# Eight-core sequence of four layers: queries and keys of the last attention projected already turned

## The chip, the cores and the metric

The kernel runs on the 8 cores of one Trainium2 chip, four on each of two dies. Every core has a TensorE (PE, matmuls and transposes; its weight loads, PEld, overlap them), a VectorE (DVE), a ScalarE (ACT), a GpSimd (POOL) and a SyncE (SP) that here only starts DMAs. The metric is the device time in microseconds of the slowest core, median of the runs.

## The reference

`x` is (2, 512, 128). Four layers follow each other: a graph attention over the first 20 tokens with label biases from an integer adjacency; an attention over windows of 128 tokens with a GELU feed-forward; a diagonal complex state space layer (S5) with a GELU feed-forward; and a full attention with a SwiGLU feed-forward, each modulated from one conditioning vector per batch. The last attention, cut to what the change touches (16 heads of 8 channels):

```python
q, k, v = jnp.split(x @ w_qkv + b_qkv, 3, axis=-1)
q = _rope(q.reshape(B, T, n_head, hd))      # o0 = x0*cos - x1*sin, o1 = x1*cos + x0*sin on neighbouring channels
k = _rope(k.reshape(B, T, n_head, hd))
attn = softmax(einsum('bhqd,bhkd->bhqk', q, k) / sqrt(hd))
out = einsum('bhqk,bhkd->bhqd', attn, v)
```

## The kernel before

Each core computes one tile of 128 output tokens of one batch. It carries all 512 tokens of the batch through the layers up to the last attention's keys and values (four tiles of 128, `NT = 4`, worked on in two halves of two tiles, `G = 2`, `NB = 2`), and only its own tile, which stands first, from the last queries on. There is no exchange between cores. Tokens lie on partitions in `X` and `xn`; `hT` is the normalised, modulated input turned to channels on partitions, made by PE transposes (`norm_turn`) and an ACT evacuation with scale and shift (`norm_evac`).

The program is written out by hand for every engine: each engine has one list of instructions in a fixed order, and semaphores join them. PSUM has eight banks of 512 float32 columns. On PE the function `claim(eng, k, name, value)` guards a bank: it waits for the semaphore that the bank's previous claim named, and leaves its own name and value for the next one. `keep_warm(k, n)` puts `n` matmuls of zeros (512 columns, bfloat16) into a bank, after the wait for that bank's last claim. They fill gaps and compute nothing.

The state space layer, as PE sees it: input projection `bbT` of both halves, `dg` times `hT` for the direct term (banks 6 and 7), `modulations_of_time()` (line 442: claims bank 1 under the name `modd_t`, eight records of one column), `keep_warm(0, 6)`, then for each half a wait for `rotout` and the output projection `xr` by `cg` (semaphore `y_mm`), `keep_warm(0, 9)`, and the feed-forward `mlp(1, ...)`. On DVE: rotation in, scans, `rotate_out(0)`, a last scan, `rotate_out(1)`, then

```python
modulation_read_of_time()      # waits modd_mm, writes modd, posts modd_t
eng.wait_ge(sem("ld_w3"), 16)
dve.tensor_reduce(lane3[:, :], ...)
residual_norm(2, ("y_mm", 0), 6, True)
```

ACT has nothing between `norm_evac(2, 1)` and the feed-forward's first `hT`.

The last attention: the projection gives tokens on partitions. For the first half it computes queries and keys of the core's own tile and keys of the second tile (384 columns), for the second half keys alone (256). Biases come in as a matmul of `row0` (one row of ones) ahead of it. DVE multiplies by the cosine table, and channel pairs crosswise by the signed sine table (`l3_rope_parts`, three products), adds the two (`l3_rope`) into an order in which head group and lane stand apart; PE transposes the tiles (`l3_qkT`, line 662); ACT evacuates the keys (`kT3`, line 976) and DVE makes four masked copies of the queries (`qm3`, times `lane3`). The scores of the first four heads wait for `kT3` of both halves and for `qm3`.

Of the kernel before, what the change touches and what calls it, by code (L numbers as in the profile page):

```python
# [17 lines left out]
ALU = mybir.AluOpType  # L18
# [3 lines left out]
P = 128  # L22
# [48 lines left out]
def build_program(nc, wf, w0, wm, w1, w2, w3, rows, xt_in, xtok_in, adj_in, out, q_scr, k_scr):  # L71
    with ExitStack() as ctx:
# [19 lines left out]
        def W(name):  # L92
            return packed[name]
# [7 lines left out]
        def carve(place, shape, dt=F32):  # L101
            n = 1
            for k in shape[1:]:
                n *= k
            words = n // 2 if dt is BF16 else n
            v = place[0][0:shape[0], place[1]:place[1] + words]
            place[1] += words
            if dt is not F32:
                v = v.bitcast(dt)
            names = "abcd"[:len(shape) - 1]  # L110
            if len(names) > 1:
                v = v.rearrange(f"p ({' '.join(names)}) -> p {' '.join(names)}", **dict(zip(names, shape[1:])))
            return v
# [72 lines left out]


        window[1] = 0
        qk3, ra3, rb3 = (carve(window, [P, S3, P]) for n in range(3))
        p3 = carve(window, [P, NP3, NT, P])  # L190
        v3 = carve(early, [P, NT, H3, PAD])
        qm3 = carve(early, [P, G3, P])
        identb, onesb = sb("identb", [P, P], BF16), sb("onesb", [P, P], BF16)
# [2 lines left out]
        ms3, mt3 = sb("ms3", [P, NG3, P], BF16), sb("mt3", [P, NG3, P], BF16)  # L196
        o3 = sb("o3", [P, H3, D3])
        gT3, sg3 = carve(early, [P, 4, P]), carve(early, [P, 4, P])
        kT3 = kT1

        PP = [ctx.enter_context(nc.psum_tensor(f"pp{j}", [P, 2, 512], F32)) for j in range(4)]

        def bank(k):
            return PP[k // 2][:, k % 2, :]
# [4 lines left out]

        QK_BANK, V_BANK = (6, 0), (7, 1)  # L210

        def qk_pieces(layer, b):

            at, pieces = 0, []
            for i in range(b * NB, (b + 1) * NB):
                lo = P if layer == 3 and i else 0
                pieces.append((i, slice(at, at + 2 * P - lo), slice(lo, 2 * P)))
                at += 2 * P - lo
            return pieces

        def turned1(w, j):

# [18 lines left out]
        def btiles(b):  # L241
            return slice(b * NB, (b + 1) * NB)

        def slots3(b):

            return slice(0, 1 + NB) if b == 0 else slice(1 + NB, S3)

        def lane(h):

            return slice(LANE * (h % G3), LANE * (h % G3) + LANE)  # L250
# [8 lines left out]
        VALUE3 = (1, 1, 1, 6)  # L259
        TOKEN3, OT3_BANK = (7, 2), 0  # L260

        Q3_BANK, K3_BANK = 5, (2, 3)


        QH_BANK = (2, 3, 6, 7)
# [32 lines left out]
        def claim(eng, k, name, value):  # L298
            if k in freed:
                eng.wait_ge(sem(freed[k][0]), freed[k][1])  # L300
            freed[k] = (name, value)

        @block.tensor
        def _(eng):
            def mm(o, l, r, start=True, stop=True):
                return pe.matmul(o, l, r, start=start, stop=stop)  # L306
# [207 lines left out]
            def qk_bias(layer, b, wt):  # L514

                if wt == 0:
                    claim(eng, QK_BANK[b], *(("rope_t3", 3 * (b + 1)) if layer == 3 else ("rope_t", 3 * (b + 1))))
                i, cols, of = qk_pieces(layer, b)[wt]
                mm(bank(QK_BANK[b])[:, cols], row0[:, :], W(f"rqkv{layer}")[:, of], i == b * NB, False)

            def qk_biases(layer, b):

                for wt in range(NB):
                    qk_bias(layer, b, wt)

            def queries_and_keys(layer, b):
                eng.wait_ge(sem("hT"), (G * 4 if layer == 3 else 0) + b + 1)
                for i, cols, of in qk_pieces(layer, b):
                    last = mm(bank(QK_BANK[b])[:, cols], hT[:, tile_cols(i)], W(f"wqkv{layer}")[:, of], False, i % NB == NB - 1)
                last.then_inc(sem("qk_mm"), 1)  # L530

            def values(layer, b):
                m = G if layer == 3 else 0
                claim(eng, V_BANK[b], "vv", m + b + 1)
                for wt in range(NB):
                    last = mm(bank(V_BANK[b])[:, tile_cols(wt)], hT[:, tile_cols(b * NB + wt)], W(f"wqkv{layer}")[:, 2 * P:3 * P])
# [5 lines left out]
            qk_bias(1, 0, 0)  # L542
            norm_turn(0, 0)
            qk_bias(1, 0, 1)
            queries_and_keys(1, 0)
            values(1, 0)
            gates()
            qk_biases(1, 1)
            norm_turn(0, 1)
            l1_qkT(0)  # L550
            queries_and_keys(1, 1)
            values(1, 1)
            modulations(1)

# [91 lines left out]
                for wt in range(NB):  # L646
                    mm(bank(6 + b)[:, tile_cols(wt)], hT[:, tile_cols(b * NB + wt)], dg[:, :], wt == 0, False)
            modulations_of_time()
            keep_warm(0, 6)
            for b in range(G):  # L650
                eng.wait_ge(sem("rotout"), b + 1)
                for wt in range(NB):
# [4 lines left out]
            mlp(1, W("wff1_2"))  # L657


            def l3_qkT(b):  # L660
                def turn(o, j):
                    return pe.transpose(o, qk3[:, j, :], ident)

                eng.wait_ge(sem("rope3"), b + 1)
                if b == 0:
                    claim(eng, Q3_BANK, "qm3", 1)
                    turn(bank(Q3_BANK)[:, 0:P], 0).then_inc(sem("qT3_mm"), 1)
                claim(eng, K3_BANK[b], "kT3", b + 1)
                for wt in range(NB):
                    last = turn(bank(K3_BANK[b])[:, tile_cols(wt)], 1 + b * NB + wt)  # L670
                last.then_inc(sem("kT3_mm"), 1)

            eng.wait_ge(sem("ld_w3"), 16)
            qk_biases(3, 0)
            norm_turn(4, 0)
            keep_warm(3, 4)
            queries_and_keys(3, 0)
            values(3, 0)
            norm_turn(4, 1)
            qk_biases(3, 1)  # L680
            queries_and_keys(3, 1)
            l3_qkT(0)
            values(3, 1)
            keep_warm(6, 3)
            l3_qkT(1)
            keep_warm(0, 2)

            def l3_scores(h):

                claim(eng, h % G3, "max3", h + 1)  # L690
                if h < G3:
                    eng.wait_ge(sem("kT3"), G)
                    eng.wait_ge(sem("qm3"), 1)
                else:
                    eng.wait_ge(sem("max3"), h - G3 + 1)

# [122 lines left out]
        def _(eng):  # L819
# [86 lines left out]
            def values_evac(layer, b):  # L906

                v, m, h = (v3, G, H3) if layer == 3 else (v1, 0, H1)
                eng.wait_ge(sem("v_mm"), m + b + 1)
                act.copy(v[:, btiles(b), :, 0:P // h], bank(V_BANK[b])[:, 0:TG].rearrange("p (t h c) -> p t h c", t=NB, h=h))\  # L910
                   .then_inc(sem("vv"), 1)

            norm_evac(0, 0)
# [252 lines left out]
        def _(eng):  # L1166
# [390 lines left out]
            norm_factors_of_time()  # L1557


            def l3_rope_parts(b):  # L1560
                s = slots3(b)
                n = (s.stop - s.start) * D3
                eng.wait_ge(sem("ld_w3"), 16)
                eng.wait_ge(sem("qk_mm"), G + b + 1)
                v = bank(QK_BANK[b])[:, 0:n * H3].rearrange("p (r h) -> p r h", h=H3)
                r1, r2 = (x[:, s, :].rearrange("p w (r h) -> p (w r) h", h=H3) for x in (ra3, rb3))
                cos, sin = (W(x)[:, s.start * D3:s.stop * D3] for x in ("cos3", "sin3"))
                tt(r1, v, cos.unsqueeze(2).to_broadcast([P, n, H3]), ALU.mult).then_inc(sem("rope_t3"), 1)
                for e in range(2):
                    tt(r2[:, e:n:2, :], v[:, 1 - e:n:2, :], sin[:, e:n:2].unsqueeze(2).to_broadcast([P, n // 2, H3]),  # L1570
                       ALU.mult).then_inc(sem("rope_t3"), 1)

            def l3_rope(b):
                s = slots3(b)
                eng.wait_ge(sem("rope_t3"), 3 * (b + 1))
                a, b2 = (x[:, s, :].rearrange("p w (r g) -> p w g r", g=G3) for x in (ra3, rb3))
                tt(qk3[:, s, :].rearrange("p w (g r) -> p w g r", g=G3), a, b2, ALU.add).then_inc(sem("rope3"), 1)

            def l3_queries():
                eng.wait_ge(sem("qT3_mm"), 1)  # L1580
                eng.wait_ge(sem("lane3"), 1)
                tt(qm3[:, :, :], bank(Q3_BANK)[:, 0:P].unsqueeze(1).to_broadcast([P, G3, P]),
                   lane3[:, :].unsqueeze(2).to_broadcast([P, G3, P]), ALU.mult).then_inc(sem("qm3"), 1)

            residual_norm(3, ("down_mm", G), 6, False)
            l3_rope_parts(0)
            l3_rope(0)
            l3_rope_parts(1)
            l3_rope(1)
            l3_queries()  # L1590

            def l3_maximum(h):
                eng.wait_ge(sem("s3_mm"), h + 1)
# [191 lines left out]
```

## Time and profile before

| | |
|---|---|
| runs, median (lowest to highest) | 132.53 us (132.31 to 132.85) |
| the profiled execution | 133.06 us, span of its slowest core 131.2 us |
| spans of the eight cores | 129.5 to 131.2 us |
| PE, DVE, ACT, POOL busy | 119.9, 90.8, 60.7, 38.9 us |
| granted TensorE clock | 1.000 on every core |

Times in the views are counted from the first instruction of core 3, the slowest. A busy PE includes the zero matmuls. Float32 matmuls show as two records each, transposes as one.

### The profile page before, as it was taken

Reading aid. Unit: us, or ns where it says so; the run is one execution under the profiler, and the core shown is the slowest. Engines: PE = TensorE matmul, PEld = TensorE weight load, DVE = VectorE, ACT = ScalarE, POOL = GpSimd, SP = SyncE. Lnnn points to the kernel's source line nnn. Section 1 sums busy time; section 2 is a strip of 40 time slices with the busy share of each in tenths; the row PEclk is TensorE's granted clock in tenths of the full one; section 3 lists DMA queues with packets and bytes.
Section 4 is the critical chain, followed back from the end, with each engine's and each line's share of the span. In section 5 each row is a group of like instructions: output and inputs, shape, how many; then the busy total and the mean of one; then the engine's idle time right before and its main releaser. Section 6 shows DMA issues by size and latency. Waiting matters only on the chain.

```text
span 131.2 us, 2733 instructions; the slowest of 8 cores (129.5 to 131.2 us)
## 1 busy us (share of the span) xinstructions
PE 119.9 (91%) x1009; PEld 84.2 (64%) x1009; DVE 90.8 (69%) x249; ACT 60.7 (46%) x125; POOL 38.9 (30%) x77
## 2 busy tenths in 40 slices
PE   6997999999889799899998998899899999986892
PEld 2245889997656356667795484479674577764381
DVE  0379699987989999766788689562585978504322
ACT  4219015644885768573741300192126047486150
POOL 1053146852027599402712200440410111100110
PEclk9999999999999999999999999999999999999999
DMA  2999999910000000000000000000000000000000
GB/s 52 230 226 333 316 253 335 329 44 0 0 7 0 0 0 0 0 5 0 2 0 0 2 5 0 0 0 0 0 5 0 0 5 0 5 0 5 0 0 20
DMA packets 2536, 7.15 MB, mean 55 GB/s; under 512 B 236, under 2 KB 1500, under 8 KB 2268
## 3 DMA queue, kind: packets, MB, share of 16 engines
q1 hardware_dynamic: 2380, 6.72, 17.6%
q10 hardware_dynamic: 144, 0.27, 0.7%
q8 instruction: 8, 0.13, 0.4%
q14 instruction: 4, 0.03, 0.1%
HBM read 6.92 MB, written 0.07 MB: 53 GB/s over the span
## 4 chain that ended last, share of the span: by engine, by line
PE 68%; DVE 17%; ACT 5%; issue 4%; DMA 3%; POOL 1%; POOLq 0%; DVEq 0%
PE pp L306 58%; DVE window L1168 4%; DMA wf_sb<-wf 3%; DVE early L1168 3%; PE pp L478 2%; PE pp L385 2%; PE pp L572 1%; DVE early L1532 1%; DVE xn L1174 1%; DVE bsum L1168 1%; ACT early L826 1%; POOL rstd L1012 1%; ACT early L903 1%; PE pp L511 1%; DVE mx L1484 1%
## 5 line engine op out<-in xcount | busy, mean ns | idle before, releaser
L306 PE MATMUL pp<-zeros 128*128 128x512 bf16 (+1 forms) x89 | 22.9, 403 | 1.5 <-POOL zeros L1014 1.0
L1012 POOL TENSOR_TENSOR rstd<-var,mhalf 128x2 f32<-128x2 f32 (+1 forms) x11 | 7.7, 701 | 47.3 <-DVE var L1174 47.3
L826 ACT ACTIVATE hT<-pp,shf,scl 128x256 f32<-128x256 f32 (+1 forms) x11 | 6.1, 555 | 25.9 <-PE pp L478 25.9
L306 PEld LDWEIGHTS pp<-zeros 128*128 128x128 bf16 (+1 forms) x89 | 8.3, 102 | 8.6 <-issue 2.8
L1594 DVE TENSOR_REDUCE nm<-pp 128x1 f32<-128x512 f32 x16 | 10.1, 683 | 3.0 <-PE pp L306 3.0
L990 ACT ACTIVATE window<-pp 128x512 f32<-128x512 f32 x16 | 8.5, 598 | 4.7 <-PE pp L306 4.7
L306 PE MATMUL pp<-hT,w_sb 128*128 128x256 f32 (+1 forms) x48 | 9.9, 353 | 0.0
L306 PE MATMUL pp<-kT,early 32*128 32x128 f32 (+1 forms) x80 | 8.9, 355 | 0.1
L306 PEld LDWEIGHTS pp<-hT,w_sb 128*128 128x128 f32 x48 | 7.5, 190 | 2.3 <-ACT hT L826 1.8
L306 PE MATMUL pp<-early,qT 128*128 128x512 f32 x16 | 7.7, 602 | 0.7 <-ACT early L903 0.7
L892 ACT ACTIVATE gT<-pp,w_sb 128x256 f32<-128x256 f32 x16 | 7.1, 473 | 1.6 <-PE pp L306 1.6
L306 PEld LDWEIGHTS pp<-wff2g,gT 128*128 128x128 f32 x64 | 7.5, 192 | 0.1
L306 PE MATMUL pp<-wff2g,gT 128*128 128x128 f32 x64 | 7.5, 275 | 0.0
L1168 DVE TENSOR_TENSOR X<-pp,Xb 128x256 f32<-128x256 f32 (+1 forms) x8 | 3.1, 390 | 6.2 <-PE pp L306 6.1
L306 PE MATMUL pp<-early,kT 32*128 32x128 f32 x128 | 7.0, 275 | 0.1
L1012 POOL TENSOR_TENSOR early<-early,mx 128x640 f32<-128x640 f32 x4 | 5.1, 1272 | 6.0 <-DVE mx L1306 6.0
L306 PEld LDWEIGHTS pp<-early,kT 32*128 32x128 f32 x128 | 6.3, 186 | 0.7 <-DVE nm L1594 0.3
L306 PEld LDWEIGHTS pp<-kT,early 32*128 32x128 f32 x80 | 5.9, 185 | 1.3 <-issue 1.0
L306 PE MATMUL pp<-vblk,early 120*128 120x144 f32 (+1 forms) x48 | 6.4, 288 | 0.0
L306 PE MATMUL pp<-w_sb,hT 128*128 128x128 f32 (+1 forms) x32 | 5.9, 322 | 0.5 <-ACT hT L826 0.5
L306 PEld LDWEIGHTS pp<-vblk,early 120*128 120x128 f32 (+1 forms) x48 | 6.0, 189 | 0.3 <-DVE early L1168 0.2
L853 ACT ACTIVATE early<-early 128x640 f32<-128x640 f32 x4 | 3.0, 738 | 6.8 <-POOL early L1012 6.8
(230 smaller groups left out, 262.3 us busy)
## 6 DMA issues: line engine op xcount, KB each, us to landing
wm_sb<-wm SPq DMA_DIRECT2D x1, 1290.0 KB, 11.2
w_sb<-w SPq DMA_DIRECT2D x1, 1078.5 KB, 17.8
rw_sb<-rows SPq DMA_DIRECT2D x1, 832.0 KB, 13.4
w_sb<-w SPq DMA_DIRECT2D x1, 790.5 KB, 14.9
early<-adj SPq DMA_DIRECT2D x2, 384.0 KB
w_sb<-w SPq DMA_DIRECT2D x1, 706.0 KB, 18.7
w_sb<-w SPq DMA_DIRECT2D x1, 311.0 KB, 6.3
xT<-xt ACTq DMA_DIRECT2D x1, 266.0 KB, 4.0
```

The source lines that it names most:

```text
L306: return pe.matmul(o, l, r, start=start, stop=stop)
L385: last = pe.transpose(PP[TURN0[g]][0:n, t, c * P:(c + 1) * P], w0p[:, g, t, c * RC:c * RC + n], ident)
L478: last = pe.transpose(bank(4 + b)[:, tile_cols(w)], xn[:, b * NB + w, :], ident)
L511: last = pe.transpose(bank(6 + j)[:, tile_cols(wt)], qk[:, b * NB + wt, j * P:(j + 1) * P], ident)
L572: last = pe.transpose(PP[TURN1[w]][:, h // 4, tile_cols(h % 4)], p1[:, w % 2, h, :], ident)
L826: return act.activation(o, i, ACT.Identity, bias=bias, scale=scale)
L853: act.activation(w0p[:, g, :, :], w0p[:, g, :, :], ACT.Exp).then_inc(sem("exp0"), 1)
L892: act.activation(gT[:, c, half(b)], bank(k % 4)[:, 0:TG], ACT.Gelu_apprx_tanh, bias=bias[:, c:c + 1])\
L990: act.activation(p3[:, n % NP3, :, :].rearrange("p k q -> p (k q)"), bank(ST3_BANK[n]), ACT.Exp, scale=float(D3) ** -0.5).then_inc(sem("ex ...
L1012: return pool.tensor_tensor(o, a, b, op)
L1168: return dve.tensor_tensor(o, a, b, op)
L1594: dve.tensor_reduce(nm3[:, h:h + 1], bank(h % G3), X_AXIS, ALU.max, negate=True).then_inc(sem("max3"), 1)
```

## The change

The last attention's queries and keys come out of the projection turned (channels on partitions), twice: once with the weights in the wanted channel order, once with channel pairs exchanged (`wqk3`, and `bqk3` for the biases). DVE then needs one product with a turned table `tab3` (cosine beside signed sine) and one sum for each of queries, first keys and second keys (the second keys' product in two parts, from two banks). The transposes `l3_qkT` and ACT's evacuations of the keys go away; the four masked copies of the queries move from one DVE product to four ACT copies scaled by a column of `lane3`. The values of the second half go to bank 4.

The weight copies and tables are made on chip, on ACT after `norm_evac(2, 1)`: two copies widen the tables to `wide3`, six make `wqk3` and `bqk3`, and two evacuate `tab3` from banks 0 and 1, where PE has transposed `wide3` (eight transposes, four to a bank) between `modulations_of_time()` and the zero matmuls, which now go to bank 3. The helper functions of the first attention's projection lose their `layer` argument and issue what they did. DVE's order in the state space layer is unchanged.

```diff
 
         window[1] = 0
-        qk3, ra3, rb3 = (carve(window, [P, S3, P]) for n in range(3))
         p3 = carve(window, [P, NP3, NT, P])
+        wide3 = carve(window, [P, 2, NT, P])
...
+        tab3 = carve(early, [P, G, 2, TG])
+        wqk3, bqk3 = (carve(early, [P, 2, 2, P]) for n in range(2))
+        qab3, kab3 = carve(early, [P, 2, P]), carve(early, [P, G, 2, TG])
+        q3 = carve(early, [P, P])
...
-        Q3_BANK, K3_BANK = 5, (2, 3)
+        Q3_BANK, K3_BANK, V3_BANK, TABLE_BANK = 2, ((6, 6), (0, 1)), (7, 4), (0, 1)
...
@@ -646,7 +642,14 @@
                 for wt in range(NB):
                     mm(bank(6 + b)[:, tile_cols(wt)], hT[:, tile_cols(b * NB + wt)], dg[:, :], wt == 0, False)
             modulations_of_time()
-            keep_warm(0, 6)
+            for b in range(G):
+                claim(eng, TABLE_BANK[b], "tab3", b + 1)
+                eng.wait_ge(sem("wide3"), 2)
+                for j in range(2):
+                    for wt in range(NB):
+                        last = pe.transpose(bank(TABLE_BANK[b])[:, tile_cols(j * NB + wt)], wide3[:, j, b * NB + wt, :], ident)
+                last.then_inc(sem("tab3_mm"), 1)
+            keep_warm(3, 6)
             for b in range(G):
                 eng.wait_ge(sem("rotout"), b + 1)
...
-            def l3_qkT(b):
-                def turn(o, j):
-                    return pe.transpose(o, qk3[:, j, :], ident)
-
-                eng.wait_ge(sem("rope3"), b + 1)
+            def l3_biases(b):
+
                 if b == 0:
-                    claim(eng, Q3_BANK, "qm3", 1)
-                    turn(bank(Q3_BANK)[:, 0:P], 0).then_inc(sem("qT3_mm"), 1)
-                claim(eng, K3_BANK[b], "kT3", b + 1)
-                for wt in range(NB):
-                    last = turn(bank(K3_BANK[b])[:, tile_cols(wt)], 1 + b * NB + wt)
-                last.then_inc(sem("kT3_mm"), 1)
-
-            eng.wait_ge(sem("ld_w3"), 16)
-            qk_biases(3, 0)
+                    claim(eng, Q3_BANK, "rope_t3", 1)
+                    for v in range(2):
+                        mm(bank(Q3_BANK)[:, tile_cols(v)], bqk3[:, v, 0, :], row0[:, :], v == 0, False)
+                for v in range(2):
+                    if b or v == 0:
+                        claim(eng, K3_BANK[b][v], "rope_t3", (2, 3 + v)[b])
+                    mm(bank(K3_BANK[b][v])[:, half(v)].rearrange("p (a q) -> p a q", q=P), bqk3[:, v, 1, :],
+                       row0[:, :].unsqueeze(1).to_broadcast([P, NB, P]), b == 1 or v == 0, False)
+
+            def l3_queries():
+
+                eng.wait_ge(sem("hT"), G * 4 + 1)
+                for v in range(2):
+                    last = mm(bank(Q3_BANK)[:, tile_cols(v)], wqk3[:, v, 0, :], hT[:, 0:P], False, v == 1)
+                last.then_inc(sem("q3_mm"), 1)
+
+            def l3_all_keys(b):
+
+                eng.wait_ge(sem("hT"), G * 4 + b + 1)
+                for v in range(2):
+                    mm(bank(K3_BANK[b][v])[:, half(v)], wqk3[:, v, 1, :], hT[:, half(b)], False, b == 1 or v == 1).then_inc(sem("k3_mm"), 1)
+
+            eng.wait_ge(sem("qk3_w"), 6)
+            l3_biases(0)
             norm_turn(4, 0)
             keep_warm(3, 4)
-            queries_and_keys(3, 0)
+            l3_queries()
+            l3_all_keys(0)
             values(3, 0)
             norm_turn(4, 1)
-            qk_biases(3, 1)
-            queries_and_keys(3, 1)
-            l3_qkT(0)
+            l3_biases(1)
+            l3_all_keys(1)
             values(3, 1)
-            keep_warm(6, 3)
-            l3_qkT(1)
-            keep_warm(0, 2)
+            keep_warm(3, 3)
...
             for b in range(G):
                 norm_evac(2, b)
+            eng.wait_ge(sem("ld_w3"), 16)
+            for j, name in enumerate(("cos3", "sin3")):
+                act.copy(wide3[:, j, :, :].rearrange("p w (g d e) -> p w g d e", g=G3, e=G3),
+                         W(name)[:, D3:].rearrange("p (w d) -> p w d", d=D3).unsqueeze(2).unsqueeze(4).to_broadcast([P, NT, G3, D3, G3]))                   .then_inc(sem("wide3"), 1)
+
+            for o, i in ((wqk3, W("wqkv3")[:, 0:2 * P]), (bqk3, W("rqkv3"))):
+                act.copy(o[:, 0, :, :].rearrange("p j (g r) -> p j g r", g=G3), i.rearrange("p (j r g) -> p j g r", j=2, g=G3))\
+                   .then_inc(sem("qk3_w"), 1)
+                for n in range(2):
+                    act.copy(o[:, 1, :, :].rearrange("p j (g d n e) -> p n j g d e", g=G3, n=2, e=G3)[:, n],
+                             i.rearrange("p (j d n e g) -> p n j g d e", j=2, n=2, e=G3, g=G3)[:, 1 - n]).then_inc(sem("qk3_w"), 1)
+            for b in range(G):
+                eng.wait_ge(sem("tab3_mm"), b + 1)
+                act.copy(tab3[:, b, :, :].rearrange("p j q -> p (j q)"), bank(TABLE_BANK[b])).then_inc(sem("tab3"), 1)
             mlp_act(1, W("bff1_2"))
 
 
             norm_evac(4, 0)
             eng.wait_ge(sem("ones_v"), 4)
             norm_evac(4, 1)
+            eng.wait_ge(sem("q3"), 1)
+            eng.wait_ge(sem("lane3"), 1)
+            for e in range(G3):
+                act.activation(qm3[:, e, :], q3[:, :], ACT.Copy, scale=lane3[:, e:e + 1]).then_inc(sem("qm3"), 1)
             values_evac(3, 0)
-            for b in range(G):
-                eng.wait_ge(sem("kT3_mm"), b + 1)
-                act.copy(kT3[:, half(b)], bank(K3_BANK[b])[:, 0:TG]).then_inc(sem("kT3"), 1)
             values_evac(3, 1)
...
-            def l3_rope_parts(b):
-                s = slots3(b)
-                n = (s.stop - s.start) * D3
-                eng.wait_ge(sem("ld_w3"), 16)
-                eng.wait_ge(sem("qk_mm"), G + b + 1)
-                v = bank(QK_BANK[b])[:, 0:n * H3].rearrange("p (r h) -> p r h", h=H3)
-                r1, r2 = (x[:, s, :].rearrange("p w (r h) -> p (w r) h", h=H3) for x in (ra3, rb3))
-                cos, sin = (W(x)[:, s.start * D3:s.stop * D3] for x in ("cos3", "sin3"))
-                tt(r1, v, cos.unsqueeze(2).to_broadcast([P, n, H3]), ALU.mult).then_inc(sem("rope_t3"), 1)
-                for e in range(2):
-                    tt(r2[:, e:n:2, :], v[:, 1 - e:n:2, :], sin[:, e:n:2].unsqueeze(2).to_broadcast([P, n // 2, H3]),
+            def l3_queries():
+
+                eng.wait_ge(sem("tab3"), 1)
+                eng.wait_ge(sem("q3_mm"), 1)
+                tt(qab3[:, :, :], bank(Q3_BANK)[:, 0:2 * P].rearrange("p (v q) -> p v q", v=2), tab3[:, 0, :, 0:P], ALU.mult)\
+                    .then_inc(sem("rope_t3"), 1)
+                eng.wait_ge(sem("rope_t3"), 1)
+                tt(q3[:, :], qab3[:, 0, :], qab3[:, 1, :], ALU.add).then_inc(sem("q3"), 1)
+
+            def l3_all_keys(b):
+
+                eng.wait_ge(sem("tab3"), b + 1)
+                if b == 0:
+                    eng.wait_ge(sem("k3_mm"), 2)
+                    tt(kab3[:, 0, :, :].rearrange("p v q -> p (v q)"), bank(K3_BANK[0][0]), tab3[:, 0, :, :].rearrange("p v q -> p (v q)"),
                        ALU.mult).then_inc(sem("rope_t3"), 1)
-
-            def l3_rope(b):
-                s = slots3(b)
-                eng.wait_ge(sem("rope_t3"), 3 * (b + 1))
-                a, b2 = (x[:, s, :].rearrange("p w (r g) -> p w g r", g=G3) for x in (ra3, rb3))
-                tt(qk3[:, s, :].rearrange("p w (g r) -> p w g r", g=G3), a, b2, ALU.add).then_inc(sem("rope3"), 1)
-
-            def l3_queries():
-                eng.wait_ge(sem("qT3_mm"), 1)
-                eng.wait_ge(sem("lane3"), 1)
-                tt(qm3[:, :, :], bank(Q3_BANK)[:, 0:P].unsqueeze(1).to_broadcast([P, G3, P]),
-                   lane3[:, :].unsqueeze(2).to_broadcast([P, G3, P]), ALU.mult).then_inc(sem("qm3"), 1)
+                else:
+                    for v in range(2):
+                        eng.wait_ge(sem("k3_mm"), 3 + v)
+                        tt(kab3[:, 1, v, :], bank(K3_BANK[1][v])[:, half(v)], tab3[:, 1, v, :], ALU.mult).then_inc(sem("rope_t3"), 1)
+                eng.wait_ge(sem("rope_t3"), 4 if b else 2)
+                tt(kT3[:, half(b)], kab3[:, b, 0, :], kab3[:, b, 1, :], ALU.add).then_inc(sem("kT3"), 1)
 
             residual_norm(3, ("down_mm", G), 6, False)
-            l3_rope_parts(0)
-            l3_rope(0)
-            l3_rope_parts(1)
-            l3_rope(1)
             l3_queries()
+            l3_all_keys(0)
+            l3_all_keys(1)
 
```

## Rows read from the trace of the kernel before

**Rows 1.** The page: busy time, and granted clock in forty slices.
```profile
PE 119.9 (91%) x1009; PEld 84.2 (64%) x1009; DVE 90.8 (69%) x249; ACT 60.7 (46%) x125; POOL 38.9 (30%) x77
...
PEclk9999999999999999999999999999999999999999
```

**Rows 2.** The chain that ended last: start us, us, what.
```profile
99.38 0.38 PE pp L662 x2
...
100.27 4.68 PE pp L306 x26
```

**Rows 3.** Timeline of PE, 76 to 84: start, us, instruction, idle before.
```profile
76.35 1.05 PE L306 MATMUL pp<-dg,hT 128*128 128x128 f32 x8
...
78.06 1.46 PE L306 MATMUL pp<-zeros 128*128 128x512 bf16 x6
79.85 1.57 PE L306 MATMUL pp<-cg,early 128*128 128x128 f32 x8 [0.34 <-DVE early L1168]
81.26 2.10 PE L306 MATMUL pp<-zeros 128*128 128x512 bf16 x9
83.70 0.41 PE L478 MATMUL pp<-w_sb,xn 128*128 128x128 f32 x2 [0.34 <-DVE xn L1174]
```

**Rows 4.** Timeline of DVE, 80 to 83.
```profile
80.23 0.42 DVE L1168 TENSOR_TENSOR early<-early,eri 128x256 f32<-128x256 f32 x1
80.57 0.15 DVE L1168 TENSOR_TENSOR modd<-pp,wm_sb 128x4 f32<-128x4 f32 x1
...
80.73 0.41 DVE L1168 TENSOR_TENSOR X<-pp,X 128x256 f32<-128x256 f32 x1
...
82.06 0.42 DVE L1168 TENSOR_TENSOR X<-pp,X 128x256 f32<-128x256 f32 x1
```

**Rows 5.** Timeline of PE, 92 to 96.
```profile
92.46 0.82 PE L306 MATMUL pp<-rw_sb,row 128*128 128x256 f32 x4
93.62 0.41 PE L478 MATMUL pp<-w_sb,xn 128*128 128x128 f32 x2 [0.35 <-DVE xn L1174]
93.87 1.02 PE L306 MATMUL pp<-zeros 128*128 128x512 bf16 x4
94.73 1.32 PE L306 MATMUL pp<-w_sb,hT 128*128 128x256 f32 x8
95.89 0.38 PE L478 MATMUL pp<-w_sb,xn 128*128 128x128 f32 x2
```

**Rows 6.** Timeline of DVE, 94 to 100.
```profile
94.90 0.48 DVE L1174 TENSOR_SCALAR xn<-X,rstd 128x128 f32<-128x128 f32 x2 [0.80 <-POOL rstd L1012]
95.71 1.09 DVE L1168 TENSOR_TENSOR window<-pp,w_sb 128x384 f32<-128x384 f32 x3 [0.33 <-PE pp L306]
...
99.19 0.68 DVE L1168 TENSOR_TENSOR early<-pp,lane 128x512 f32<-128x512 f32 x1
```

**Rows 7.** Timeline of ACT, 84 to 100.
```profile
84.15 0.57 ACT L826 ACTIVATE hT<-pp,shf,scl 128x256 f32<-128x256 f32 x1 [8.88 <-PE pp L478]
...
96.36 0.56 ACT L826 ACTIVATE hT<-pp,shf,scl 128x256 f32<-128x256 f32 x1 [1.73 <-PE pp L478]
...
99.80 0.37 ACT L976 COPY kT<-pp 128x256 f32<-128x256 f32 x1 [1.10 <-PE pp L662]
```

**Rows 8.** Timeline of PE, two runs elsewhere that give prices.
```profile
38.50 0.66 PE L511 MATMUL pp<-w_sb,window 128*128 128x128 f32 x4
...
86.24 2.81 PE L306 MATMUL pp<-hT,w_sb 128*128 128x256 f32 x12
```

**Rows 9.** ACT groups by form: busy us, mean ns, idle before.
```profile
L990 ACT ACTIVATE window<-pp 128x512 f32<-128x512 f32 x16 | 8.5, 598 | 4.7 <-PE pp L306 4.7
...
L903 ACT ACTIVATE early<-pp,w_sb 128x128 f32<-128x128 f32 x4 | 1.2, 388 | 0.0
```

**Rows 10.** Timeline of PE, its opening.
```profile
1.00 3.60 PE L306 MATMUL pp<-zeros 128*128 128x512 bf16 x8 [1.00 <-POOL zeros L1014]
```

**Rows 11.** What PE waited for: us in total, times, longest.
```profile
PE pp L751 <- DVE os L1614: 0.8, 1, 0.8
```

More of the change, by code:

```diff
@@ L210, in build_program, with qk_pieces @@
         QK_BANK, V_BANK = (6, 0), (7, 1)
[L212 to L219, printed above, removed]
+        def qk_pieces(b):
+            return [(b * NB + wt, slice(wt * 2 * P, (wt + 1) * 2 * P), slice(0, 2 * P)) for wt in range(NB)]
         def turned1(w, j):
@@ L242, in btiles @@
             return slice(b * NB, (b + 1) * NB)
-        def slots3(b):
-            return slice(0, 1 + NB) if b == 0 else slice(1 + NB, S3)
         def lane(h):
@@ L512, in l1_qkT, with qk_bias, qk_biases, queries_and_keys @@
                     last.then_inc(sem("qkT_mm"), 1)
-            def qk_bias(layer, b, wt):
+            def qk_bias(b, wt):
                 if wt == 0:
[L517 to L521, printed above, removed]
+                    claim(eng, QK_BANK[b], "rope_t", 3 * (b + 1))
+                i, cols, of = qk_pieces(b)[wt]
+                mm(bank(QK_BANK[b])[:, cols], row0[:, :], W("rqkv1")[:, of], i == b * NB, False)
+            def qk_biases(b):
                 for wt in range(NB):
[L524 to L529, printed above, removed]
+                    qk_bias(b, wt)
+            def queries_and_keys(b):
+                eng.wait_ge(sem("hT"), b + 1)
+                for i, cols, of in qk_pieces(b):
+                    last = mm(bank(QK_BANK[b])[:, cols], hT[:, tile_cols(i)], W("wqkv1")[:, of], False, i % NB == NB - 1)
                 last.then_inc(sem("qk_mm"), 1)
@@ L533, in values @@
                 m = G if layer == 3 else 0
-                claim(eng, V_BANK[b], "vv", m + b + 1)
+                k = (V3_BANK if layer == 3 else V_BANK)[b]
+                claim(eng, k, "vv", m + b + 1)
                 for wt in range(NB):
-                    last = mm(bank(V_BANK[b])[:, tile_cols(wt)], hT[:, tile_cols(b * NB + wt)], W(f"wqkv{layer}")[:, 2 * P:3 * P])
+                    last = mm(bank(k)[:, tile_cols(wt)], hT[:, tile_cols(b * NB + wt)], W(f"wqkv{layer}")[:, 2 * P:3 * P])
                 last.then_inc(sem("v_mm"), 1)
@@ L541, in _ @@
             eng.wait_ge(sem("row0"), 2)
-            qk_bias(1, 0, 0)
+            qk_bias(0, 0)
             norm_turn(0, 0)
-            qk_bias(1, 0, 1)
-            queries_and_keys(1, 0)
+            qk_bias(0, 1)
+            queries_and_keys(0)
             values(1, 0)
             gates()
-            qk_biases(1, 1)
+            qk_biases(1)
             norm_turn(0, 1)
             l1_qkT(0)
-            queries_and_keys(1, 1)
+            queries_and_keys(1)
             values(1, 1)
@@ L692, in l3_scores @@
                     eng.wait_ge(sem("kT3"), G)
-                    eng.wait_ge(sem("qm3"), 1)
+                    eng.wait_ge(sem("qm3"), G3)
                 else:
@@ L909, in values_evac @@
                 eng.wait_ge(sem("v_mm"), m + b + 1)
-                act.copy(v[:, btiles(b), :, 0:P // h], bank(V_BANK[b])[:, 0:TG].rearrange("p (t h c) -> p t h c", t=NB, h=h))\
+                act.copy(v[:, btiles(b), :, 0:P // h], bank((V3_BANK if layer == 3 else V_BANK)[b])[:, 0:TG].rearrange("p (t h c) -> p t h c", t=NB, h=h))\
                    .then_inc(sem("vv"), 1)
```

## The prediction

> **What bounds the kernel now.** I read the page first. PE is busy for 119.9 of 131.2 us and its granted clock is full in all forty slices [rows 1]; but part of that is matmuls of zeros that only fill gaps, so busy time is no bound here, and the question is which wait ends last in the two stages touched. The chain of waits in order of time answers: through the state space scan it runs over DVE, then over PE through the second feed-forward block, and at the edit it goes turned keys (`l3_qkT`, line 662), then the first scores at 100.27 us [rows 2]. So anything that moves the start of the first scores moves the end by as much, and so does anything that delays the scan's output projection, since the chain passes there too.
>
> The timelines of the two stages give the rest. First, PE between 76 and 84 us: modulations of time, six zero matmuls, then at 79.85 us the output projection (`xr` by `cg`) [rows 3]. Beside it, DVE: second rotation, the read of `modd` (80.57 to 80.72), and at once, at 80.73, the residual sum that reads the projection [rows 4]. DVE is never held there: PE's projection of the first half is done before DVE gets to it. Second, PE, DVE and ACT between 92 and 100.3 us [rows 5, 6, 7].
>
> **How I price PE.** A run of matmuls takes a step each plus one tail. Zero matmuls: 6 take 1.46, 9 take 2.10 [rows 3]; step (2.10 - 1.46) / 3 = 0.213 us, tail 1.46 - 6 x 0.213 = 0.18. A float32 matmul shows as two records: four with 128 columns (8 records) take 1.05 [rows 3], so (1.05 - 0.18) / 4 = 0.22 each; six with 256 columns take 2.81 [rows 8], so 0.44 each. Four transposes take 0.66 [rows 8]: (0.66 - 0.18) / 4 = 0.12 each.
>
> **Part 1: the wait brought into the state space stage.** ACT is idle there for 8.88 us before 84.15 [rows 7], that is from 75.27. It gains two copies of 512 elements (0.60 each, as the 512-element row), six copies of 128 or 256 elements (at most 0.39 each) and, after PE, two evacuations of 512 (0.60) [rows 9]. Copies: 1.2 + 6 x 0.39 = 3.5 us, over at 78.8. This hides under the scan; uncovered it and the two evacuations would cost up to 4.7 us. PE needs `wide3` at 78.06, ready at about 76.5. Should the broadcast reads cost twice the row, 77.7 still does.
>
> PE gains eight transposes. The first four (bank 0, long free) run at 78.06 to 78.54. The other four go to bank 1, and the claim of bank 1 finds the claim that `modulations_of_time` made just before it: it waits for `modd_t`. That is posted by `modulation_read_of_time` on DVE, which the program puts behind both rotations: 80.72 [rows 4]. PE takes its queue in order, and behind the waiting transposes stand the six zero matmuls and the output projection, for which DVE waits next. There is no deadlock, only delay:
> - wait over at 80.72 + 0.07 = 80.79
> - four transposes 4 x 0.12 = 0.48: 81.27
> - six zero matmuls 6 x 0.213 = 1.28: 82.55
> - projection of the first half 2 x 0.22 + tail 0.18: 83.17, DVE's sum starts at 83.21
>
> DVE's sum started at 80.73, so **+2.48 us**. The second half of the projection ends 0.44 later, before DVE asks for it 1.33 us on [rows 4]. The nine zero matmuls behind it end at 82.55 + 0.88 + 9 x 0.213 = 85.3, and the transposes of the normalised tiles come 2.97 us after DVE's sum (80.73 to 83.70 [rows 3, 4]), at 86.18: they cover nothing and cost nothing. Bounds: if zero matmuls issued faster under a backlog the part is not below 2.2; if semaphores took 0.1 more at each of three hops, 2.8.
>
> The Trainium skill says (PSUM — Partial Sum Buffer, Engine vs sequencer instructions) that on TensorE a weight load may overlap matmuls in flight, but matmuls start and complete in program order. No row here has a blocked matmul overtaken; by that rule nothing behind the bank-1 transposes can slip past, which is what the sum above takes as given.
>
> **Part 2: the last attention.** All times now relative to before, to be shifted by 2.48 at the end.
> - Biases: 2 matmuls of 128 columns and 2 of 256, 0.44 + 0.88 = 1.32, for 384 columns in 0.65 (0.82 with the tail [rows 5]). They start at 92.46, so PE is free at 93.78; the normalised tile was taken at 93.62. **+0.16**, and after the transposes and four zero matmuls the first projection starts at 94.89, before 94.73 [rows 5].
> - Queries, keys, values of the first half: 0.44 + 0.88 + 0.44 = 1.76 us against 1.1: PE turns to the second normalised half at 96.65, before 95.89 [rows 5]. Nothing of that is hidden by DVE: this half is ready at 94.90 + 0.48 = 95.38 [rows 6].
> - ACT's second `hT`: turned tile 96.65, 0.47 later ACT starts as now (95.89 to 96.36 [rows 5, 7]), 97.12 to 97.68. PE's second biases, 0.88, run from 96.90 to 97.78 and cover that.
> - Second keys: two matmuls of 256 columns, the first visible at 97.78 + 0.44 + 0.18 = 98.40, the second at 98.84. DVE: the second product 98.88 to 99.29, then the sum, 0.42, to 99.75 [rows 4]. The first half's product of 512 (0.68, as the 512 row [rows 6]) and sum end at about 97.6, and the query's product and sum (0.41 + 0.3) before 96.3: hidden.
> - The masked queries: four ACT copies scaled by a column, 0.39 each at most [rows 9], from 97.7 to 99.2, hidden by the keys by 0.5.
> - PE: values 0.44 and three zero matmuls end at 98.66 + 0.44 + 0.64 = 99.74. First scores at about 99.8.
>
> Gone are the chain's pieces on the other side: products and sums of 384 and 256 elements on DVE (1.09 for the first three [rows 6]), five transposes, two ACT evacuations of keys, the last ending at 99.80 + 0.37 = 100.17 [rows 7], and the 512-element mask product (0.68 [rows 6]). First scores were at 100.27 [rows 2]: **-0.47 us**. Bounds: PE alone cannot be free before 99.75, so the gain is not above 0.55; if strided or bank-switching costs add 0.1 at each of five hops, it is nil.
>
> **Sum.** 2.48 - 0.47 = +2.01. The profiled execution took 133.06 us (span 131.2): 135.07. It lies 0.53 above the median of the runs, 132.53, so 134.54 for the median, of which I give 134.5. What is behind the first scores is paced as before. A difference under 0.5% (0.66 us) can hardly be told from none in this kernel.
>
> **The rivals.**
> 1. *The clock falls* (chance 0.13). PE's longest wait after the first microsecond is 0.8 us now [rows 11], and the granted clock stays full [rows 1]. After the change PE stands still from 78.7 to 80.8, 2.1 us, and what surrounds that is one-column matmuls and transposes. If the clock dropped, the price is that of the opening: 8 zero matmuls in 3.60 us, 0.43 a step [rows 10], twice the 0.213 (the page gives the full clock there too; the row's step is my estimate for the lower of the two levels, 1.2 against 2.4 GHz). The 2.2 us from 80.8 to the projection double, +2.2, and if the feed-forward's first half is slow as well, up to 2.5 more: 136.7 to 139.2. For it: the gap is nearly three times any now. Against: it is short, and dense zero matmuls follow at once. The rule of the Trainium skill (TensorE: Matmul & The Clock Gate, Part 1: The HAM clock gate, and Part 4: PE-mode transpose) is that a monitor sets the clock by how busy the array has lately been, and that transposes do not count as busy; it speaks for this rival. Whether it holds here no trace of before shows.
> 2. *The claim does not hold PE* (0.08): were `modd_t` posted before PE reaches bank 1, eight transposes would end at 79.02, zero matmuls at 80.30, the projection at 80.92, DVE's sum would start at 80.96, +0.23, and the whole be -0.24: 132.3, no measurable change. For it: only a DVE order other than the one in the program. The other side of my forecast is decided here: the delay must be below 1.13 (0.47 + 0.66) for the kernel not to be slower; that needs `modd_t` before 80.72 - (2.48 - 1.13) = 79.37, where it is at 80.72 [rows 4].
> 3. *Stall as forecast, no gain in part 2* (0.12): product, sum and ACT copies cost more than the nearest rows, scores at or after the present distance: +2.5 to +3, 135.0 to 135.5.
> 4. *Stall as forecast and gain as forecast*: 0.65, own range 133.9 to 135.0. The last 0.02: faster by something in the masked queries or table load that I don't see.
>
> The range goes from 133.6 to 136.8 and leaves rival 2 and most of rival 1 out. Slower by over 0.5%: cases 1, 3, 4, 0.90; within 0.5%: 0.08; faster: 0.02.
>
> **What the profile would show.** PE: four transposes at 78.06, then a gap of about 2.1 us ended by DVE's `modd`; four more at 80.8; projection at 82.6. DVE: an idle time of about 2.5 us before the sum at 83.2 that was not there. ACT: copies from 75.3 to under 79. From the `xn` transposes on, all shifted by 2.5 until 96.1; second `hT` about 0.75 later still; first scores 6.0 to 6.2 us after the transpose of the first half (now 6.65). Granted clock 1.00 throughout. The prediction is wrong if that gap is missing, if ACT's copies outlast 80.8 (then ACT, not DVE, holds PE), or if the gap costs clock.

## The result, and the profile after

The changed kernel takes 136.35 us (median of 4 runs; before 132.61, 4 runs), ratio 1.0273, 95% interval 1.0251 to 1.0296: +3.7 us, slower. Forecast were 134.5, with a range of 133.6 to 136.8. Single executions that the chip disturbs, with any kernel, are left out of all ratios here. The profiled execution took 136.25 us, span 134.4.

Four of the eight cores, each with its span and mean granted clock:

```profile
core 2: 133.7 us, clock 0.987
core 3: 132.5 us, clock 1.000
core 4: 133.7 us, clock 0.987
core 5: 134.4 us, clock 0.987
```

Seven of eight cores have 0.987; core 3 alone has 1.000, as all had before. That gives a comparison inside one execution: the same program with and without the loss of clock. First PE on core 3, the rows that answer to [rows 3] (start, us, instruction, idle before):

```profile
76.46 0.95 PE L301 MATMUL pp<-tpe,wm_sb 128*128 128x1 f32 x8
77.27 0.63 PE L650 MATMUL pp<-w_sb,window 128*128 128x128 f32 x4
79.99 0.66 PE L650 MATMUL pp<-w_sb,window 128*128 128x128 f32 x4 [2.09 <-DVE modd L1196]
80.49 1.46 PE L301 MATMUL pp<-zeros 128*128 128x512 bf16 x6
81.78 1.05 PE L301 MATMUL pp<-cg,early 128*128 128x128 f32 x8
82.67 2.11 PE L301 MATMUL pp<-zeros 128*128 128x512 bf16 x9
```

The standstill of 2.09 us is there, ended by DVE's `modd`; then transposes, six zero matmuls, projection, in that order. The same on core 5, the slowest:

```profile
77.66 0.63 PE L650 MATMUL pp<-w_sb,window 128*128 128x128 f32 x4
80.39 1.11 PE L650 MATMUL pp<-w_sb,window 128*128 128x128 f32 x4 [2.10 <-DVE modd L1196]
81.30 2.56 PE L301 MATMUL pp<-zeros 128*128 128x512 bf16 x6
83.69 1.05 PE L301 MATMUL pp<-cg,early 128*128 128x128 f32 x8
84.58 2.11 PE L301 MATMUL pp<-zeros 128*128 128x512 bf16 x9
```

The standstill is as long, but the second four transposes take 1.11 us against 0.66, the six zero matmuls 2.56 against 1.46; the projection is at full speed again. PE alone on core 5 in four stretches (us, PE busy, granted clock, DMA share, GB/s):

```profile
77.00:80.30 3.30, 1.29 (x13) 0.97 0.02 5
80.30:81.30 1.00, 0.91 (x5) 0.50 0.00 0
81.30:83.40 2.10, 2.10 (x6) 0.50 0.00 0
83.70:87.00 3.30, 2.99 (x18) 1.00 0.00 0
```

On this core the granted clock is 0.50, the lower of the two levels (1.2 GHz), from the end of the standstill on, and from 83.7 us it is full again. On core 4 the standstill ended at 80.02 us, and the clock fell only about 1.1 us later, while PE worked without a pause:

```profile
80.10:81.00 0.90, 0.90 (x7) 1.00 0.00 0
81.20:82.20 1.00, 1.00 (x4) 0.50 0.00 0
```

DVE, core 3 and then core 5, answering to [rows 4]:

```profile
79.79 0.15 DVE L1196 TENSOR_TENSOR modd<-pp,wm_sb 128x4 f32<-128x4 f32 x1
...
82.43 0.42 DVE L1196 TENSOR_TENSOR X<-pp,X 128x256 f32<-128x256 f32 x1 [2.40 <-PE pp L301]
```

```profile
80.18 0.15 DVE L1196 TENSOR_TENSOR modd<-pp,wm_sb 128x4 f32<-128x4 f32 x1
...
84.33 0.42 DVE L1196 TENSOR_TENSOR X<-pp,X 128x256 f32<-128x256 f32 x1 [3.92 <-PE pp L301]
```

Cores start at different moments, so I measure from the start of the `modd` read, which nothing of the change delays: it comes 5.86 to 5.88 us after ACT's second `hT` of that stage on every core of every kernel here. Before, the residual sum came 0.16 after it on every core; now 2.64 on core 3 and 3.79 to 4.31 on the others. The first scores came 19.70 after it; now 21.82 on core 3 and 22.98 to 23.50 on the others. So the stall is 2.48 us and the low clock 1.2 to 1.7 more; from the first scores to the last instruction it is 30.9 us on every core, as before (30.9 to 31.0).

Last, the attention on core 3, answering to [rows 5]:

```profile
95.48 0.38 PE L473 MATMUL pp<-w_sb,xn 128*128 128x128 f32 x2
95.70 1.02 PE L301 MATMUL pp<-zeros 128*128 128x512 bf16 x4
96.56 1.53 PE L301 MATMUL pp<-hT,early 128*128 128x128 f32 x8
97.93 0.61 PE L301 MATMUL pp<-w_sb,hT 128*128 128x128 f32 x4
98.37 0.38 PE L473 MATMUL pp<-w_sb,xn 128*128 128x128 f32 x2
98.59 1.03 PE L301 MATMUL pp<-row,early 128*128 128x256 f32 x4
99.46 1.13 PE L301 MATMUL pp<-hT,early 128*128 128x256 f32 x4
100.43 0.61 PE L301 MATMUL pp<-w_sb,hT 128*128 128x128 f32 x4
100.87 0.81 PE L301 MATMUL pp<-zeros 128*128 128x512 bf16 x3
101.61 1.47 PE L301 MATMUL pp<-kT,early 32*128 32x512 f32 x8
```

PE never waits between the transposes of the first half and the first scores: 6.13 us of work end to end, 6.65 before. On DVE the last sum of the keys ends at 101.51, a tenth ahead of the scores; ACT's masked queries are done earlier (on core 5 at 102.48, scores at 103.52).

### The profile page after: what moved, and what is told of

It is laid out like the page before. It is cut to its first block, busy times and chain, and to the rows that moved or that the text cites. A ratio compares the mean times of both kernels' runs of the same rounds, so it can differ in the third digit from the quotient of the medians.

```text
span 134.4 us, 2762 instructions; the slowest of 8 cores (132.5 to 134.4 us)
## 1 busy us (share of the span) xinstructions
PE 122.1 (91%) x1018; PEld 86.4 (64%) x1018; DVE 89.9 (67%) x247; ACT 65.8 (49%) x137; POOL 39.6 (29%) x77
## 4 chain that ended last, share of the span: by engine, by line
PE 74%; DVE 14%; ACT 5%; issue 3%; POOL 1%; POOLq 0%; DVEq 0%; ACTq 0%
PE pp L301 64%; DVE early L1196 3%; DVE window L1196 2%; PE pp L473 2%; PE pp L380 2%; PE pp L568 1%; DVE early L1560 1%; DVE bsum L1196 1%; ACT early L839 1%; POOL rstd L1040 1%; ACT early L916 1%; DVE xn L1202 1%; PE pp L506 1%; DVE mx L1512 1%; PE pp L650 1%
## 5 line engine op out<-in xcount | busy, mean ns | idle before, releaser
L301 PE MATMUL pp<-zeros 128*128 128x512 bf16 (+1 forms) x87 | 23.4, 417 | 1.5 <-POOL zeros L1042 1.0
L1040 POOL TENSOR_TENSOR early<-kT,w_sb 128x512 f32<-128x512 f32 x4 | 4.6, 1164 | 4.8 <-ACT kT L911 4.4
```

Source lines behind the costliest of these rows:

```text
L1040: return pool.tensor_tensor(o, a, b, op)
```

## The experiments

In the table: ratio to the kernel before with its interval, and from the profile the time from the `modd` read to DVE's sum and to the first scores, on cores whose clock stayed full through the scan and on those where it fell.

| kernel | ratio (95%) | sum after `modd` | scores after `modd` | cores whose clock fell in the scan |
|---|---|---|---|---|
| before | 1 | 0.16 | 19.70 | 0 of 8 |
| changed | 1.0273 (1.0251 to 1.0296) | 2.64; fell: 3.79 to 4.31 | 21.82; fell: 22.98 to 23.50 | 7 |
| e1, tables in bank 5 | 0.9979 (0.9963 to 0.9995) | 0.33 | 19.51 | 0 |
| e2, gap filled with zero matmuls | 1.0163 (1.0135 to 1.0190) | 2.65 | 21.83 | 0 |
| e3, before with the wait alone | 1.0246 (1.0220 to 1.0272) | fell: 2.78 to 3.60 | fell: 22.41 to 23.16 | 8 |
| e4, values late | 0.9952 (0.9929 to 0.9976) | 0.16 | 18.90 | 0 |
| e5, gap filled with transposes | 1.0135 (1.0074 to 1.0195) | 2.64 | 21.83 | 0 |
| e6, no zero matmuls behind | 1.0126 (1.0028 to 1.0224) | 1.34; fell: 1.35 to 2.22 | 20.53; fell: 21.24 to 21.40, one 22.45 | 7 |
| e7, first part alone | 1.0313 (1.0229 to 1.0396) | 2.64; fell: 3.99 to 4.32 | 22.18; fell: 23.53 to 23.87 | 6 |
| e8, biases split | 0.9923 (0.9888 to 0.9959) | 0.16 | 18.78 | 0 |

Beside e5 to e8, two executions of the kernel before that count in the ratios (134.05 and 134.25 us) had one core with a clock of 0.987. They pull these four ratios down a little: by the medians (134.83 and 131.86 us against 132.69) e5 is at 1.016 and e8 at 0.994.

The theory: the claim of bank 1 holds PE; the stall delays the chain by 2.5 us; standing still also costs the clock; and the attention by itself gains. The rivals: the new work on ScalarE and PE costs by itself, or the clock falls for another reason.

**e1: the second tables into bank 5.**

```diff
-        ... V3_BANK, TABLE_BANK = 2, ((6, 6), (0, 1)), (7, 4), (0, 1)
+        ... V3_BANK, TABLE_BANK = 2, ((6, 6), (0, 1)), (7, 4), (0, 5)
```

> The changed kernel with the second half of the tables turned into bank 5 instead of bank 1; nothing else differs. Theory (PE is held by the claim of bank 1, and the clock falls because of the standstill): no wait for the read of modd, granted clock 1.000 on every core, DVE's residual sum after the scan 0.2 to 0.3 us later than before, first scores 6.1 us after the transpose of the first half (6.65 before): 132.2 to 132.5, ratio 0.997 to 1.000. Rival (the eight transposes, the copies on ScalarE and their traffic cost the time by themselves): over 134, ratio over 1.01.

Measured 132.39 us (before beside it 132.67), ratio 0.9979. PE on core 3:

```profile
76.85 0.95 PE L301 MATMUL pp<-tpe,wm_sb 128*128 128x1 f32 x8
77.66 1.07 PE L650 MATMUL pp<-w_sb,window 128*128 128x128 f32 x8
78.57 1.46 PE L301 MATMUL pp<-zeros 128*128 128x512 bf16 x6
79.86 1.16 PE L301 MATMUL pp<-cg,early 128*128 128x128 f32 x8
```

Eight transposes in one run and nothing waits. One bank number carries the whole loss, 3.7 us and the sign. All of the copies, tables and transposes are still there, so they cost next to nothing: DVE's sum is 0.17 late.

**e2: the standstill filled with zero matmuls.**

```diff
             for b in range(G):
+                if b:
+                    keep_warm(3, 10)
                 claim(eng, TABLE_BANK[b], "tab3", b + 1)
```

> The changed kernel with ten zero matmuls into bank 3 between the two halves of the table transposes; the wait for bank 1 stays. They take 10 x 0.213 = 2.1 us, the length of the standstill. Theory (wait and clock are two costs, and the standstill is what takes the clock): granted clock 1.000 on every core, DVE's sum 2.5 us late as on the one core of the changed kernel whose clock stayed, ratio 1.015 (134.6). Rival (the clock falls for another reason, as the ScalarE copies or the one-column matmuls): clock 0.987 on most cores and the ratio of the changed kernel, 1.027.

Measured 134.8 us, ratio 1.0163, no core's clock below full through the scan, sum 2.65 and scores 21.83 after `modd`: what core 3 of the changed kernel shows. (The profiled execution took 139.88 us because core 5 was late before the scan; from `modd` on it shows the same distances as the others.) The wait costs the same with the clock held, and the clock is the difference from 1.0163 to 1.0273, 1.5 us.

**e3: the wait alone in the kernel before.**

```diff
             modulations_of_time()
+            eng.wait_ge(sem("modd_t"), 1)
             keep_warm(0, 6)
```

> The kernel before with one wait more: PE waits for the read of modd between the modulations of time and the six zero matmuls; no tables, no copies, no new attention. PE stands still from about 78.2 to 80.8, 2.6 us against the 2.1 of the changed kernel. Theory: DVE's sum comes 80.79 + 1.28 + 0.62 - 80.69 = 2.0 us late at full clock, and the clock falls as in the changed kernel, 1.3 to 1.9 us more: 135.9 to 136.5, ratio 1.025 to 1.030. Rival (transposes or the copies are needed for the clock to fall): clock 1.000, ratio 1.015.

Measured 135.9 us, ratio 1.0246, just under the 1.025 to 1.030 that was expected; clock 0.987 on all eight cores. PE on core 7:

```profile
76.57 0.95 PE L306 MATMUL pp<-tpe,wm_sb 128*128 128x1 f32 x8
80.12 2.74 PE L306 MATMUL pp<-zeros 128*128 128x512 bf16 x6 [2.59 <-DVE modd L1169]
82.65 1.26 PE L306 MATMUL pp<-cg,early 128*128 128x128 f32 x8
```

One wait, without tables, copies or another attention, takes the clock. The cores differ in how much of the path met the low clock (no core kept it, so its price at this place has no comparison inside the run): scores 22.41 after `modd` where the sum came 2.8 after it, 23.16 where it came 3.6.

**e5: the standstill filled with transposes.**

```diff
             for b in range(G):
+                if b:
+                    eng.wait_ge(sem(freed[3][0]), freed[3][1])
+                    for i in range(18):
+                        pe.transpose(bank(3)[:, tile_cols(i % 4)], wide3[:, i % 2, i % 4, :], ident)
                 claim(eng, TABLE_BANK[b], "tab3", b + 1)
```

> The changed kernel with eighteen more transposes of the widened tables into bank 3 between the two halves of the table transposes (their results are overwritten and not used); the wait for bank 1 stays. They take 18 x 0.12 = 2.2 us, the length of the standstill, in the place of the ten zero matmuls of the run before. If what takes the clock is that PE stands still, the clock stays at 1.000 and the ratio is 1.016, as with the zero matmuls. If transposes do not hold the clock, it falls on most cores (0.987) and the ratio is 1.025 to 1.03.

Measured 134.8 us, ratio 1.0135; sum 2.64 and scores 21.83 after `modd` on all eight cores. PE on core 5:

```profile
77.79 0.63 PE L654 MATMUL pp<-w_sb,window 128*128 128x128 f32 x4
78.26 2.13 PE L649 MATMUL pp<-w_sb,window 128*128 128x128 f32 x18
80.51 0.66 PE L654 MATMUL pp<-w_sb,window 128*128 128x128 f32 x4
81.00 1.46 PE L301 MATMUL pp<-zeros 128*128 128x512 bf16 x6
```

Float32 transposes hold the clock as well as zero matmuls. The Trainium skill (TensorE: Matmul & The Clock Gate, Part 4: PE-mode transpose) says that the full clock does not engage for transposes, since they do not count as busy in the same way; in this stretch the measurement says otherwise, as the clock stayed at 1.00 through 18 of them. Its other rule, that the clock follows how busy the array has lately been (Part 1: The HAM clock gate), agrees with core 5 of the changed kernel: 0.50 after 2.10 us of standing.

**e6: without the six zero matmuls behind the tables.**

```diff
-            keep_warm(3, 6)
```

> The changed kernel without the six zero matmuls behind the table transposes; the wait for bank 1 and the standstill stay. At full clock DVE's sum would come 0.07 + 0.48 + 0.62 - 0.01 = 1.2 us late instead of 2.5, so they would be half of the stall. Theory: the clock falls as before, but fewer matmuls of the chain meet the low clock (transposes and the projection's first half, 0.9 us more), the rest of it falls on zero matmuls behind the projection, which end near the time at which the normalised tiles come: 1.2 + 0.9 - 0.5 to 1.0 more than that, 134.3 to 135.2, ratio 1.012 to 1.020. Rival: with less work at hand the low clock lasts longer and the loss is that of the changed kernel, 1.027.

Ratio 1.0126, from two executions (134.03 and 135.33 us); the interval ends below the rival's 1.027. On the one core with full clock the sum comes 1.34 after `modd`, 1.18 late: the zero matmuls were half of the stall. On five of the seven others the scores come 0.71 to 0.73 later than on that core, and on one 0.87; on the seventh, core 1, whose clock was low for longer (mean 0.975), 1.92. In the changed kernel the low clock cost 1.2 to 1.7. Core 0, and below it core 7 with the full clock, show where it goes now:

```profile
81.62 3.42 PE L301 MATMUL pp<-zeros 128*128 128x512 bf16 x9
84.87 0.38 PE L473 MATMUL pp<-w_sb,xn 128*128 128x128 f32 x2
```

```profile
81.81 2.11 PE L301 MATMUL pp<-zeros 128*128 128x512 bf16 x9
84.55 0.41 PE L473 MATMUL pp<-w_sb,xn 128*128 128x128 f32 x2 [0.63 <-DVE xn L1201]
```

DVE's sum comes at most 0.01 us later after `modd` on core 0 than on core 7; the low clock falls on the nine zero matmuls behind the projection. At full clock PE has 0.63 us of idle time behind them, which takes up a part of the loss; at the low clock the transposes of the normalised tile wait for them, and the rest is paid there.

**e7: the first part of the change alone, the last attention as before** (copies and tables are made and not used; `wide3` has a place of its own in SBUF).

```diff
-            keep_warm(0, 6)
+            for b in range(G):
+                claim(eng, TABLE_BANK[b], "tab3", b + 1)
+                ...
+                last.then_inc(sem("tab3_mm"), 1)
+            keep_warm(3, 6)
```

> The kernel before with the first part of the change alone: ScalarE's widened tables, weight and bias copies, the eight table transposes with the claim of bank 1, and the zero matmuls in bank 3; the last attention is as before and uses none of it. Theory (the parts add): the loss of the changed kernel without the attention's gain of 0.5 us: 136.7 to 137.0, ratio 1.031. Rival (the attention's part gains nothing or loses): 136.4 or less, ratio 1.027 or less.

Ratio 1.0313, as the theory has it, though its interval (1.0229 to 1.0396) does not exclude the rival's 1.027. The profile does: on its two cores with full clock the scores come 22.18 after `modd`, 2.48 later than before, and the changed kernel's core 3 has 21.82. The attention gains 0.36 us. These two cores stood still as long as the others:

```profile
77.59 0.64 PE L658 MATMUL pp<-w_sb,wide 128*128 128x128 f32 x4
80.32 0.66 PE L658 MATMUL pp<-w_sb,wide 128*128 128x128 f32 x4 [2.09 <-DVE modd L1193]
80.81 1.46 PE L310 MATMUL pp<-zeros 128*128 128x512 bf16 x6
```

**e4 and e8: towards a version that keeps the gain.** e4 is e1 with two zero matmuls behind the tables and the values of both halves after the second keys:

```diff
-            keep_warm(3, 6)
+            keep_warm(3, 2)
...
             l3_all_keys(0)
-            values(3, 0)
             norm_turn(4, 1)
             l3_biases(1)
             l3_all_keys(1)
+            values(3, 0)
             values(3, 1)
-            keep_warm(3, 3)
+            keep_warm(3, 1)
```

> The changed kernel with bank 5 for the second tables, two zero matmuls behind the table transposes instead of six, the values of the first half moved behind the second keys, and one zero matmul instead of three ahead of the scores. The two zero matmuls end about when the rotated first half comes, so DVE's sum is not late; in the attention the second half's keys come 0.44 us earlier. Theory: first scores 5.7 us after the transpose of the first half, 0.9 earlier than before: 131.7, ratio 0.993. Rival (what follows the scores takes it back, as the evacuations of the values or the table load in front of the first exponentials): ratio 0.997 to 1.0.

Measured 131.83 us (12 runs), ratio 0.9952: the scores 18.90 after `modd`, 0.80 earlier than before; the last instruction comes 49.8 to 49.9 after it against 50.6 to 50.7, so next to nothing of it is given back. Expected were 0.9 and 0.993; 0.993 is just inside the interval. e8 adds:

```diff
             # in l3_biases(b), between the queries' and the keys' biases
+                if b == 0:
+                    norm_turn(4, 0)
...
             l3_biases(0)
-            norm_turn(4, 0)
-            keep_warm(3, 4)
```

> The run with the values late, and the keys' biases of the first half (two matmuls of 256 columns, 0.88 us) moved behind the transposes of the first normalised half, in the place of the four zero matmuls (0.85 us) there. PE then takes the first half without the delay of 0.16 us: 131.65, ratio 0.994, first scores 5.7 us after that transpose as before. Rival (the PE is not what paces it there, or float32 biases end later than the zeros did): the same time as with the values late, 131.8.

Ratio 0.9923 (0.9888 to 0.9959), scores 18.78 after `modd`, 0.12 earlier than in e4: in the profile a gain of nearly the size expected, in the timing not to be told from e4 (medians 131.86 and 131.83). The normalised tile is now what PE waits for:

```profile
92.03 0.61 PE L301 MATMUL pp<-row,early 128*128 128x128 f32 x4
93.19 0.41 PE L473 MATMUL pp<-w_sb,xn 128*128 128x128 f32 x2 [0.55 <-DVE xn L1202]
93.44 1.03 PE L301 MATMUL pp<-row,early 128*128 128x256 f32 x4
```

Both beat the kernel before and the changed one.

## Why the prediction was right and where it was wrong

**The wait, right.** The claim of bank 1 holds PE until `modd` is read, and behind it stand the zero matmuls and the projection. Forecast +2.48 us at DVE's sum; core 3 of the changed kernel, e2, e5 and the two cores of e7 all show 2.64 against 0.16, that is 2.48. Its parts too: e6 without the zero matmuls is 1.18 late, forecast as 0.07 + 0.48 + 0.62.

**The copies on ScalarE, hidden, right**, in 3.57 us on core 5 where I had 3.5, but not by my prices: the two strided copies of 256 elements took 0.66 us each, over the 0.39 that I took as the most for any of the six, and overlaps between neighbours gave it back. They end at 78.35; the two wide copies for which PE waits were done at 75.90 and wanted at 77.66. e1 shows that they cost nothing on the path.

**The attention, right in sign, too large.** Forecast -0.47, measured -0.36 (21.82 against 22.18). The delay of the first transposes by the longer biases is there as priced: on core 3 they come 13.05 us after DVE's sum, 12.89 before, +0.16 (forecast +0.16). The distance from there to the scores is 6.13, where 6.02 was in the sum: the terms too small are the second keys, after which the next run started 0.97 on where I had 0.88, and the first half's projections, 1.81 against 1.76 (96.56 to 98.37).

**The clock, wrong.** The step that failed is "Granted clock 1.00 throughout", with rival 1 at a chance of 0.13 and the argument against it that the gap "is short, and dense zero matmuls follow at once". A standstill of 2.1 us was enough on 7 of 8 cores of the changed kernel and on 6 of 8 in e7, one of 2.6 us on 8 of 8 in e3; and the zero matmuls behind it are no cover: on core 4 the clock fell while they ran, on core 5 they ran at the low clock from the start, and they stand ahead of the projection. In all four executions of the changed kernel together 26 of 32 cores had a mean clock of 0.988 or less, in e3 31 of 32, in e2 and e5, with the standstill filled, none of 64. Since the kernel's time is that of the slowest of eight cores, one core losing the clock is enough. This is the missing 1.5 us (e2 against the changed kernel). The case that happened is rival 1's mechanism, below its price: I had 2.2 us up to the projection and 2.5 in the feed-forward; measured were 1.2 to 1.7 in all, because only a part of the stretch up to the sum met the low clock on most cores, and the feed-forward met none of it on any: from DVE's sum to the scores it is 19.2 us on all eight. That the range held the time is luck. The case forecast reached to 135.0 us, rival 3 to 135.5, and rival 1 began at 136.7, so the measured 136.35 lies where no case was priced, inside a range that ran to 136.8; the forecast itself was 1.9 us short of the measurement.

**Rival 2** (the claim does not hold PE) did not happen in the changed kernel, but e1 is that case made: forecast +0.23 at the sum and -0.24 in the whole, measured +0.17 and -0.19 (scores 19.51 against 19.70).

The four points of the theory of the experiments stand: the claim (e1), the stall (e2), the clock (e2, e3, e5) and the attention's gain (e7). Open is why core 3 of the changed kernel and two cores of e7 kept the clock through a standstill as long as the others'; no run here tells these cores apart beforehand.

## What to carry to other kernels

Where banks are handed on by a claim, read for each new use who the last claimant's reader is and where that reader stands in its engine's order: here a bank number decided between 0.3 us gained and 3.7 lost. Zero matmuls kept the clock here where they took the place of the standstill (e2); behind it they did not, they ran at the low clock in part, and they were half of the stall. In a program on eight cores a loss that strikes a core by chance is paid nearly every time (at least six cores lost it in each execution of the changed kernel), so it belongs to the forecast rather than to the tail of the range.

## What the hardware showed that I had not expected

A TensorE that stood still for 2.1 us was granted 0.50 of its clock on 13 of 16 cores (changed kernel and e7), and on core 5 what followed took 1.7 times as long (transposes 1.11 against 0.66 us for four, zero matmuls 2.56 against 1.46 for six). Float32 transposes issued back to back, 18 in 2.13 us, kept the clock full through the scan on all eight cores, and so did ten zero matmuls. All eight cores then agree to 0.02 us in the distance from the `modd` read to the first scores, where with the clock lost they spread over 0.5 us.

A standstill is not the only thing before which the clock fell. In the profiled execution of e4 (133.55 us), core 3 lost it far from the change, after PE had been busy for 2.5 us on end, and had the longest span, 131.7 us against 128.8 to 130.2 on the others:

```profile
8.00:10.50 2.50, 2.50 (x11) 1.00 1.02 267
10.70:13.90 3.20, 3.20 (x9) 0.50 1.10 348
```

In the kernel before a single core had a mean clock of 0.987 in 3 of the 17 executions beside e5 to e8. These losses were too rare to move a median, and no run here shows what brings them on.
